# Value products of both key halves in every second step of a fused attention and feed-forward kernel

## The chip, the core and the metric

The kernel runs on one core of one Trainium2 chip. A core has TensorE (PE, matrix products; its weight loads are PEld), VectorE (DVE), ScalarE (ACT), GpSimd (POOL) and SyncE (SP, which here issues transfers). The engines run beside one another and wait for one another through semaphores. The metric is the device time of one execution in microseconds (us); less is better.

## What is computed

The reference, cut to what matters:

```python
xn = _layernorm(x)                     # x: 32 batches x 256 rows x 128
q = _rope(xn @ Wq.T + bq); k = _rope(xn @ Wk.T + bk); v = xn @ Wv.T + bv
# 16 heads of 8 columns each
scores = einsum('bhqd,bhkd->bhqk', q, k) * 8 ** -0.5
attn = softmax(scores)
vals = einsum('bhqk,bhkd->bhqd', attn, v)
x + vals @ Wo.T + bo + ffn(xn)         # ffn: fp8-quantised xn times fp8-quantised weight, plus bias, as bf16
```

## The kernel before

A batch (256 rows) goes through eight steps, s = 0 to 7; a step takes two of the 16 heads. In each step TensorE makes the scores of two heads twice: once with the keys as rows of the output (`score_cols`, into ps_cols, from which the probabilities come) and once with the queries as rows (`score_rows`, into ps_rows, for the row maxima of a batch that lies further ahead: step 3 starts the batch after next). VectorE reduces ps_rows to `maxima`, 128 x 1024 at a time; ScalarE takes the exponential of ps_cols, one head of 128 x 512 at a time, into `probs`. ps_cols has one buffer for each of the two heads of a step, j = 0 and 1, so a step's scores of head j wait for the exponential of the step before (`await_cols`). ps_rows has two buffers in turn.

`sum_values` multiplies the probabilities with the values, two steps behind the scores: four heads (a quad t) at a time, the first key half (kt = 0) in an even step, the second (kt = 1) in the odd step behind it. The finished sums are copied from ps_values by ScalarE (`copy_values`, L660) in step 1 of the next batch.

Everything else of a batch is a side job: TensorE writes the single tile ps_side, and ScalarE or VectorE reads it, before the next job may write it. The tables `EVEN` and `ODD` (L43) set in which step of an even or odd batch each job runs and for which batch: "k0", "k1" (at even batches) and "q0", "q1" (at odd ones) project keys and queries of the pair of batches ahead, ScalarE copies them to `turned`, GpSimd rotates and cuts them into f16 parts (`cut`), SP stores them to a scratch in memory and loads them back as q_stack and k_stack. "v0", "v1" project the values into `v_pad`. "turn_maxima" transposes the maxima, ScalarE copies them to `max_rows`, and SP loads them into q_stack (`load_shift`). "turn_values", "turn_heads" and "out" transpose the sums, divide them (VectorE: `inverse`, `heads`), transpose the heads (ScalarE: `headsT`) and multiply with Wo and the feed-forward weight; VectorE adds the biases (`ffn`, `attn`), GpSimd finishes (`finish`), SP stores.

Each engine has its own program, written out step by step: within a step TensorE does `scores`, `sum_values`, `side_job` (`pe_batch`), ScalarE two exponentials, the copy of the values where due, and its part of the job (`act_batch`), VectorE the maxima, its part of the job, and in step 6 the scaling of the feed-forward input x8 (`dve_batch`). GpSimd in each batch does the cut of q or k, `finish`, `add_bias`, `quantise`. Four batches make a round; rounds 1 to 5 are a loop in the program, the others are written out. Batches -4 to -1 are a lead-in with jobs of their own (`FIRST_JOBS`).

Of the kernel before, what the change touches and what calls it, by code (L numbers as in the profile page):

```python
# [14 lines left out]
BATCH, SEQ, HEADS = 32, 256, 16  # L15
# [14 lines left out]
UNROLL = 4  # L30
# [9 lines left out]

EVEN = {1: ("turn_heads", -2), 2: ("out", -2), 3: ("k0", 4), 4: ("turn_maxima", 1), 5: ("turn_values", -1),  # L43
        6: ("k1", 4)}
ODD = {0: ("v0", 1), 1: ("turn_heads", -2), 2: ("out", -2), 3: ("v1", 1), 4: ("turn_maxima", 1),
       5: ("turn_values", -1), 6: ("q0", 5), 7: ("q1", 5)}


# [12 lines left out]
def job_at(n, k, s):  # L61


    if n is not None and n < 0:
        name, j = FIRST_JOBS.get((n, s), (None, 0))
        return name, j - n
    return (ODD if k % 2 else EVEN).get(s, (None, 0))


def plan_side_jobs():  # L70

    at = {}
    for n in range(-4, BATCH + 2):
        for s in range(8):
            name, ahead = job_at(n, n, s)
            if name and 0 <= n + ahead < BATCH:
                at[name, n + ahead] = len(at)
    return at


def attention_and_ffn(nc, tables, x, wq, bq, wk, bk, wv, bv, wo, bo, wf, bf, out):
    side_at = plan_side_jobs()
    per_round = len(EVEN) * 2 + len(ODD) * 2

# [5 lines left out]
    def batch(it, k):  # L90
        return it * UNROLL + k
# [43 lines left out]
    with ExitStack() as ctx:  # L135
        def sbuf(name, shape, dt):
            return ctx.enter_context(nc.sbuf_tensor(name, shape, dt))

        def psum(name, shape, dt):
            return ctx.enter_context(nc.psum_tensor(name, shape, dt))  # L140

        def sem(name):
            return ctx.enter_context(nc.semaphore(name))
# [54 lines left out]
        probs = sbuf("probs", [P, 8, 2 * SEQ], F32)  # L198
        v_pad = sbuf("v_pad", [P, UNROLL, 2, HEADS, 32], F32)
# [19 lines left out]
        ps_values = psum("ps_values", [P, 2 * SEQ], F32)  # L219
# [47 lines left out]
        probs_ready = sem("probs_ready")  # L267
        values_summed = sem("values_summed")
# [278 lines left out]
        def _(act):  # L547
# [65 lines left out]
            def exponential(it, k, h):  # L613

                if not exists(it, k):
                    return
                done = batch(it, k) * HEADS + h
                if h % 4 == 0:

                    if due(count := batch(it, k) * QUADS + h // 4 - 1):  # L620
                        act.wait_ge(values_summed, count)
                act.wait_ge(cols_scored, done + 1)
                nc.scalar.activation(probs[:, h % 8, :], ps_cols[:, h % 2, :], ACT.Exp, scale=SCALE)\  # L623
                  .then_inc(probs_ready, 1)
# [35 lines left out]
            def copy_values(it, k):  # L660
                if exists(it, k):
                    act.wait_ge(values_summed, batch(it, k) * QUADS + QUADS)

                    if due(count := side("turn_values", it, k - 1)):
                        act.wait_ge(side_written, count)
                    nc.scalar.copy(valuesT[:], ps_values[:]).then_inc(values_copied, 1)  # L666

            def act_batch(it, k):
                for s in range(8):
                    exponential(it, k, 2 * s)  # L670
                    exponential(it, k, 2 * s + 1)
                    if s == 1:
                        copy_values(it, k - 1)
                    if group := group_at(NORM_GROUPS, it, k, s):
                        take_root(group)
                        if GROUP_BUFS <= group + 2 < GROUPS:
                            load_group(group + 2)
                        normalise(group)
                    side_job(it, k, s)
                    if group := group_at(TURN_GROUPS, it, k, s):  # L680
                        copy_group(group)
# [257 lines left out]
        def _(pe):  # L939
            mm = nc.tensor.matmul  # L940
# [14 lines left out]
            for i in range(3):  # L955
                ins = nc.tensor.transpose(ps_side[:, 3 * i:3 * i + 3], bias_rows[:, i + 1, :], ident[0:3, 0:3])
# [69 lines left out]

            def sum_values(it, k, s):

                k, s = (k, s - 2) if s >= 2 else (k - 1, s + 6)
                if not exists(it, k):  # L1030
                    return
                buf, t, kt = k % UNROLL, s // 2, s % 2
                g, e = t // 2, t % 2
                if kt == 0:
                    pe.wait_ge(probs_ready, batch(it, k) * HEADS + 4 * t + 4)
                if s == 0:

                    if due(count := batch(it, k)):
                        pe.wait_ge(values_copied, count)
                    pe.wait_ge(side_read, side("v1", it, k - k % 2))  # L1040
                for j in range(4):
                    h = 4 * t + j
                    ins = mm(ps_values[32 * j:32 * j + 32, g * SEQ:(g + 1) * SEQ], v_pad[:, buf, kt, h, :],  # L1043
                             probs[:, h % 8, kt * SEQ:(kt + 1) * SEQ],
                             start=(e == 0 and kt == 0), stop=(e == 1 and kt == 1))
                if kt == 1:
                    ins.then_inc(values_summed, 1)

            def side_job(it, k, s):
                name, ahead = job(it, k, s)  # L1050
# [115 lines left out]
```

## Time and profile before

| | |
|---|---|
| runs shown | 496.14, 497.95, 499.22 us; median 497.95 us |
| profiled execution | 497.53 us, span of the trace 495.5 us |
| TensorE busy in the span | 426.6 us (86%) |
| VectorE | 417.2 us (84%) |
| ScalarE | 367.7 us (74%) |
| GpSimd | 308.5 us (62%) |
| value products (L1043) | 164.7 us busy, 2048 instructions |
| exponentials (L623) | 278.4 us busy, 512 with a mean of 600 ns |
| row maxima (L859) | 311.7 us busy, 256 with a mean of 1227 ns |
| chain that ended last | PE 48%, DVE 13%, issue 12%, ACT 11%, DMA 5%, POOL 5% |

Busy time on TensorE counts matmuls that overlap one another once, and the end of a matmul is modelled, so the distance from start to start tells more than a duration. A matmul in f32 stands twice in the trace, so a group of four value products shows as x8.

### The profile page before, as it was taken

To read this page: it belongs to the slowest core of one execution; us is meant where nothing else is said; L and a number is where in the kernel's file an instruction comes from. 1 tells how busy PE (TensorE), PEld (TensorE's weight loads), DVE (VectorE), ACT (ScalarE), POOL (GpSimd) and SP (SyncE) were. 2 spreads that over 40 slices of the span, in tenths; PEclk is the share of its full clock that TensorE was granted. 3 is DMA by queue.
4 is the path that set the end of the run, shared out by engine and by line. 5 is a ranking of instruction groups with operands and counts; after the bars stand their busy time and mean duration, and the time that the engine had idled before them with its cause. 6 is when DMAs were issued, how large, how long until landed. Compare 5 with 4: busy or idle time off the path is not lost.

```text
span 495.5 us, 15342 instructions
## 1 busy us (share of the span) xinstructions
PE 426.6 (86%) x5004; PEld 177.7 (36%) x5004; DVE 417.2 (84%) x689; ACT 367.7 (74%) x814; POOL 308.5 (62%) x386
## 2 busy tenths in 40 slices
PE   0453889999999999999999999999999999989994
PEld 0333332334343434343333333333434343434332
DVE  4999797888889888988898988998898989889611
ACT  2555427878888878888888878888787888878881
POOL 4375473677776766677667666766776777722233
PEclk9865556999999999999999999999999999999997
DMA  8435024142414241515142332424142424130010
GB/s 239 132 105 171 2 86 119 65 131 69 131 61 142 70 146 54 159 54 156 57 135 78 116 97 90 123 75 131 62 137 75 139 77 139 56 110 23 25 44 21
DMA packets 82539, 48.34 MB, mean 98 GB/s; under 512 B 4163, under 2 KB 80326, under 8 KB 82502
## 3 DMA queue, kind: packets, MB, share of 16 engines
q1 hardware_dynamic: 74182, 43.67, 28.9%
q10 hardware_dynamic: 8320, 4.19, 3.0%
q8 instruction: 21, 0.34, 0.3%
q14 instruction: 16, 0.13, 0.1%
HBM read 26.09 MB, written 17.30 MB: 88 GB/s over the span
## 4 chain that ended last, share of the span: by engine, by line
PE 48%; DVE 13%; issue 12%; ACT 11%; DMA 5%; POOL 5%; SPq 3%; ACTq 1%; DVEq 0%; POOLq 0%
PE ps_values L1043 15%; PE ps_cols L1012 13%; ACT probs L623 9%; PE ps_side L1062 6%; PE ps_side L1068 4%; PE ps_side L1103 3%; DMA k_stack<-scratch_k 3%; PE ps_side L1080 3%; DMA xg<-in_L_attn_x 2%; DVE maxima L859 2%; DVE stats L710 2%; DVE heads L875 2%; PE ps_side L1097 1%; DVE inverse L869 1%; DVE largest L763 1%
## 5 line engine op out<-in xcount | busy, mean ns | idle before, releaser
L859 DVE TENSOR_REDUCE maxima<-ps_rows 128x4 f16<-128x1024 f32 x256 | 311.7, 1227 | 33.6 <-PE ps_rows L989 30.4
L623 ACT ACTIVATE probs<-ps_cols 128x512 f32<-128x512 f32 x512 | 278.4, 600 | 51.2 <-PE ps_cols L1012 49.3
L1043 PE MATMUL ps_values<-probs,v_pad 128*32 128x256 f32 x2048 | 164.7, 393 | 4.5 <-ACT valuesT L666 1.3
L1012 PE MATMUL ps_cols<-q_stack,k_stack 32*128 32x256 f16 x1024 | 138.8, 275 | 16.9 <-ACT probs L623 6.8
L989 PE MATMUL ps_rows<-k_stack,q_stack 32*128 32x256 f16 x1024 | 138.7, 282 | 2.9 <-ACT xnT L594 2.0
L507 POOL TENSOR_SCALAR x_magic<-x_magic 128x256 f32<-128x256 f32 x32 | 13.0, 407 | 110.8 <-DVE x_magic L909 70.0
L1012 PEld LDWEIGHTS ps_cols<-q_stack,k_stack 32*128 32x128 f16 x1024 | 42.6, 92 | 108.0 <-ACT probs L623 64.6
L1043 PEld LDWEIGHTS ps_values<-probs,v_pad 128*32 128x32 f32 x2048 | 41.3, 108 | 60.7 <-issue 60.0
L470 POOL TENSOR_TENSOR turned<-turned,table 128x512 f32<-128x512 f32 x32 | 40.7, 1273 | 9.1 <-ACT turned L637 8.9
L637 ACT ACTIVATE turned<-ps_side,bias_cols 128x256 f32<-128x256 f32 x64 | 30.4, 474 | 20.7 <-PE ps_side L1062 19.6
L989 PEld LDWEIGHTS ps_rows<-k_stack,q_stack 32*128 32x128 f16 x1024 | 41.5, 93 | 8.8 <-issue 3.4
L476 POOL TENSOR_TENSOR rotated<-turned 128x512 f32<-128x512 f32 x32 | 40.8, 1276 | 2.5
L473 POOL TENSOR_TENSOR turned<-turned,table 128x512 f32<-128x512 f32 x32 | 40.9, 1278 | 0.0
L485 POOL TENSOR_TENSOR parts<-rotated,parts 128x512 f16<-128x512 f32 x32 | 37.1, 1158 | 2.7
L526 POOL TENSOR_TENSOR result<-attn,ffn 128x256 f32<-128x256 f32 x32 | 21.5, 671 | 19.0 <-DVE attn L895 19.0
L894 DVE SCALAR_TENSOR_TENSOR ffn<-ps_side,small,bf_rows 128x256 bf16<-128x256 f32 x32 | 15.5, 484 | 20.7 <-PE ps_side L1106 20.3
L1062 PE MATMUL ps_side<-xc,wqT 128*64 128x256 f32 x128 | 23.7, 452 | 4.6 <-DMA xc<-xnT 2.1
L657 ACT COPY v_pad<-ps_side 128x128 f32<-128x128 f32 x64 | 13.9, 269 | 16.9 <-PE ps_side L1068 16.9
L513 POOL TENSOR_TENSOR x_sum<-x_clipped,x_magic 128x256 f32<-128x256 f32 x32 | 23.2, 726 | 4.7 <-POOL x_clipped L509 0.2
L1062 PE MATMUL ps_side<-xc,wkT 128*64 128x256 f32 x128 | 22.3, 428 | 3.9 <-ACT turned L637 2.0
L447 POOL TENSOR_SCALAR xn<-xg,minus_mean,rstd 128x128 f32<-128x128 f32 x24 | 11.1, 474 | 22.5 <-DVE rstd L748 22.5
L1068 PE MATMUL ps_side<-wvT,xc 128*128 128x128 f32 x128 | 23.8, 311 | 1.4 <-DVE small L881 1.3
(99 smaller groups left out, 461.9 us busy)
## 6 DMA issues: line engine op xcount, KB each, us to landing
q_stack<-scratch_q SPq DMA_DIRECT2D x32, 256.0 KB, 3.5
k_stack<-scratch_k SPq DMA_DIRECT2D x32, 256.0 KB, 3.8
xg<-in_L_attn_x ACTq DMA_DIRECT2D x8, 512.0 KB, 5.4
xc<-xnT SPq DMA_DIRECT2D x16, 256.0 KB, 2.4
scratch_q<-parts SPq DMA_DIRECT2D x16, 256.0 KB, 2.5
scratch_k<-parts SPq DMA_DIRECT2D x16, 256.0 KB, 2.5
x_rows<-in_L_attn_x SPq DMA_DIRECT2D x32, 128.0 KB, 2.1
out<-result SPq DMA_DIRECT2D x32, 128.0 KB, 2.0
```

The costliest lines, as they stand in the source:

```text
L470: g.tensor_tensor(turned[:, c, 1, :].rearrange("p (two w) -> p two w", two=2), q[:, ::-1], table[:, T_SIN:T_SIN + 2 * SEQ].rearrange("p (t ...
L473: g.tensor_tensor(turned[:, c, 2, :].rearrange("p (two w) -> p two w", two=2), q, cos, ALU.mult)\
L476: g.tensor_tensor(rotated[:], turned[:, c, 1, :], turned[:, c, 2, :], ALU.add).then_inc(pool_rotated, 1)
L485: g.tensor_tensor(parts[:, c, :, 1], whole, parts[:, c, :, 0], ALU.subtract).then_inc(low_cut, 1)
L623: nc.scalar.activation(probs[:, h % 8, :], ps_cols[:, h % 2, :], ACT.Exp, scale=SCALE)\
L637: ins = nc.scalar.activation(turned[:, c, 0, two * SEQ:(two + 1) * SEQ], ps_side[:, 0:SEQ], ACT.Identity, bias=bias_cols[:, two, c:c + 1])
L859: v.tensor_reduce(to, ps_rows[u % 2][:], AX.X, ALU.max, negate=True).then_inc(rows_reduced, 1)
L989: ins = mm(ps_rows[u % 2][:, j, half, :], q_stack[rows, buf, t, half * P:(half + 1) * P], k_stack[rows, buf, t, :], start=True, stop=True)
L1012: ins = mm(ps_cols[:, j, kt * SEQ:(kt + 1) * SEQ], k_stack[rows, buf, t, kt * P:(kt + 1) * P], q_stack[rows, buf, t, :], start=True, stop= ...
L1043: ins = mm(ps_values[32 * j:32 * j + 32, g * SEQ:(g + 1) * SEQ], v_pad[:, buf, kt, h, :], probs[:, h % 8, kt * SEQ:(kt + 1) * SEQ], start= ...
L1062: ins = mm(ps_side[b * P // 2:(b + 1) * P // 2, 0:SEQ], w[:, two * P // 2:(two + 1) * P // 2], xc[:, r, b * SEQ:(b + 1) * SEQ], start=True ...
L1068: ins = mm(ps_side[:, i * P:(i + 1) * P], xc[:, r, b * SEQ + i * P:b * SEQ + (i + 1) * P], wvT[:], start=True, stop=True)
```

## The change

The value products of both key halves run one behind the other in the even steps, and odd steps have none. The condition that was asked for at kt == 0 is asked for once per quad, and the semaphore values_summed rises in the even step. `copy_values` moves from step 1 to step 0. In the tables of jobs an even batch has k0 in step 1 (was 3), turn_heads in 2 (was 1), out in 3 (was 2), k1 in 7 (was 6); an odd batch has v1 in step 1 (was 3), turn_heads in 2 (was 1), out in 3 (was 2). The number of instructions that compute is the same.

```diff
-EVEN = {1: ("turn_heads", -2), 2: ("out", -2), 3: ("k0", 4), 4: ("turn_maxima", 1), 5: ("turn_values", -1),
-        6: ("k1", 4)}
-ODD = {0: ("v0", 1), 1: ("turn_heads", -2), 2: ("out", -2), 3: ("v1", 1), 4: ("turn_maxima", 1),
+EVEN = {1: ("k0", 4), 2: ("turn_heads", -2), 3: ("out", -2), 4: ("turn_maxima", 1), 5: ("turn_values", -1),
+        7: ("k1", 4)}
+ODD = {0: ("v0", 1), 1: ("v1", 1), 2: ("turn_heads", -2), 3: ("out", -2), 4: ("turn_maxima", 1),
        5: ("turn_values", -1), 6: ("q0", 5), 7: ("q1", 5)}
...
-                    if s == 1:
+                    if s == 0:
                         copy_values(it, k - 1)
...
             def sum_values(it, k, s):
 
+                if s % 2:
+                    return
...
-                buf, t, kt = k % UNROLL, s // 2, s % 2
+                buf, t = k % UNROLL, s // 2
                 g, e = t // 2, t % 2
-                if kt == 0:
-                    pe.wait_ge(probs_ready, batch(it, k) * HEADS + 4 * t + 4)
+                pe.wait_ge(probs_ready, batch(it, k) * HEADS + 4 * t + 4)
...
-                for j in range(4):
-                    h = 4 * t + j
-                    ins = mm(ps_values[32 * j:32 * j + 32, g * SEQ:(g + 1) * SEQ], v_pad[:, buf, kt, h, :],
-                             probs[:, h % 8, kt * SEQ:(kt + 1) * SEQ],
-                             start=(e == 0 and kt == 0), stop=(e == 1 and kt == 1))
-                if kt == 1:
-                    ins.then_inc(values_summed, 1)
+                for kt in range(2):
+                    for j in range(4):
+                        h = 4 * t + j
+                        ins = mm(ps_values[32 * j:32 * j + 32, g * SEQ:(g + 1) * SEQ], v_pad[:, buf, kt, h, :],
+                                 probs[:, h % 8, kt * SEQ:(kt + 1) * SEQ],
+                                 start=(e == 0 and kt == 0), stop=(e == 1 and kt == 1))
+                ins.then_inc(values_summed, 1)
```

On TensorE, steps 6 and 7 of an odd batch with the two q jobs, before (L1012 and L989 are the scores of step 7, L1043 the values, L1062 the q jobs):

```order
L1043 MATMUL ps_values<-probs,v_pad 32x256 x4
L1062 MATMUL ps_side<-xc,wqT 64x256 x2
L1012 MATMUL ps_cols<-q_stack,k_stack 128x256
L989 MATMUL ps_rows<-k_stack,q_stack 128x256
L1012 MATMUL ps_cols<-q_stack,k_stack 128x256
L989 MATMUL ps_rows<-k_stack,q_stack 128x256
L1012 MATMUL ps_cols<-q_stack,k_stack 128x256
L989 MATMUL ps_rows<-k_stack,q_stack 128x256
L1012 MATMUL ps_cols<-q_stack,k_stack 128x256
L989 MATMUL ps_rows<-k_stack,q_stack 128x256
L1043 MATMUL ps_values<-probs,v_pad 32x256 x4
L1062 MATMUL ps_side<-xc,wqT 64x256 x2
```

The same place on TensorE in the changed kernel (the values are now L1045, the q jobs L1063):

```order
L1045 MATMUL ps_values<-probs,v_pad 32x256 x8
L1063 MATMUL ps_side<-xc,wqT 64x256 x2
L1012 MATMUL ps_cols<-q_stack,k_stack 128x256
L989 MATMUL ps_rows<-k_stack,q_stack 128x256
L1012 MATMUL ps_cols<-q_stack,k_stack 128x256
L989 MATMUL ps_rows<-k_stack,q_stack 128x256
L1012 MATMUL ps_cols<-q_stack,k_stack 128x256
L989 MATMUL ps_rows<-k_stack,q_stack 128x256
L1012 MATMUL ps_cols<-q_stack,k_stack 128x256
L989 MATMUL ps_rows<-k_stack,q_stack 128x256
L1063 MATMUL ps_side<-xc,wqT 64x256 x2
```

Between q0 and q1 only the scores of step 7 are left; the values that stood there come ahead of q0.

On ScalarE, the end of step 1 of an even batch in the loop, before (L623 is an exponential, L662 and L665 the waits of `copy_values`, L666 its copy, L647 the copy of turn_heads):

```order
L623 ACTIVATE probs<-ps_cols 128x512
L622 REGISTER_ALU
L623 ACTIVATE probs<-ps_cols 128x512
L662 ISA
L665 ISA
L666 COPY valuesT<-ps_values 128x512
L631 REGISTER_ALU
L646 REGISTER_ALU
L647 COPY headsT<-ps_side 128x256
```

And steps 0 and 1 of the same batch in the changed kernel (L637 is the copy of the k0 job):

```order
L623 ACTIVATE probs<-ps_cols 128x512
L662 ISA
L665 ISA
L666 COPY valuesT<-ps_values 128x512
L622 REGISTER_ALU
L623 ACTIVATE probs<-ps_cols 128x512
L622 REGISTER_ALU
L623 ACTIVATE probs<-ps_cols 128x512
L631 REGISTER_ALU
L636 ISA
L637 ACTIVATE turned<-ps_side,bias_cols 128x256
```

The copy of the values stands ahead of the exponentials of step 1 instead of behind them, and the copy behind them is that of k0.

## Rows read from the trace of the kernel before

**Rows 1.** Stretches: us, busy us (instructions) per engine, TensorE's clock, DMA share, GB/s

```profile
205.00:230.00 25.00, 23.82 (x304) 9.77 (x308) 22.64 (x28) 20.49 (x46) 17.84 (x22) 1.00 0.32 100
```

**Rows 2.** Timeline of TensorE: start us, us; first scores of three even batches, two step-3 scores

```profile
203.81 0.28 PE L1012 MATMUL ps_cols<-q_stack,k_stack 32*128 32x256 f16 x1
...
229.34 0.28 PE L1012 MATMUL ps_cols<-q_stack,k_stack 32*128 32x256 f16 x1
...
234.37 0.28 PE L1012 MATMUL ps_cols<-q_stack,k_stack 32*128 32x256 f16 x1
...
255.44 0.28 PE L1012 MATMUL ps_cols<-q_stack,k_stack 32*128 32x256 f16 x1
...
260.17 0.28 PE L1012 MATMUL ps_cols<-q_stack,k_stack 32*128 32x256 f16 x1
```

**Rows 3.** Timeline of TensorE within the pair that starts at 203.81

```profile
204.94 0.28 PE L1012 MATMUL ps_cols<-q_stack,k_stack 32*128 32x256 f16 x1
...
205.75 0.64 PE L1043 MATMUL ps_values<-probs,v_pad 128*32 128x256 f32 x8
206.32 0.44 PE L1097 MATMUL ps_side<-table,heads 128*128 128x128 f32 x2
206.69 0.28 PE L1012 MATMUL ps_cols<-q_stack,k_stack 32*128 32x256 f16 x1
...
207.78 0.71 PE L1103 MATMUL ps_side<-woT,headsT 128*128 128x128 f32 x4
...
208.54 0.28 PE L1012 MATMUL ps_cols<-q_stack,k_stack 32*128 32x256 f16 x1
...
208.87 0.64 PE L1043 MATMUL ps_values<-probs,v_pad 128*32 128x256 f32 x8
...
214.27 0.65 PE L1062 MATMUL ps_side<-xc,wkT 128*64 128x256 f32 x4
214.85 0.28 PE L1012 MATMUL ps_cols<-q_stack,k_stack 32*128 32x256 f16 x1
...
217.36 0.71 PE L1068 MATMUL ps_side<-wvT,xc 128*128 128x128 f32 x4
218.00 0.28 PE L1012 MATMUL ps_cols<-q_stack,k_stack 32*128 32x256 f16 x1
```

**Rows 4.** Timeline of ScalarE in the same pair

```profile
204.30 2.15 ACT L623 ACTIVATE probs<-ps_cols 128x512 f32<-128x512 f32 x4
206.53 0.59 ACT L666 COPY valuesT<-ps_values 128x512 f32<-128x512 f32 x1
207.01 0.38 ACT L647 COPY headsT<-ps_side 128x256 f32<-128x256 f32 x1
...
208.96 1.09 ACT L623 ACTIVATE probs<-ps_cols 128x512 f32<-128x512 f32 x2 [0.58 <-PE ps_cols L1012]
...
214.97 0.47 ACT L637 ACTIVATE turned<-ps_side,bias_cols 128x256 f32<-128x256 f32 x1 [0.26 <-PE ps_side L1062]
215.34 2.15 ACT L623 ACTIVATE probs<-ps_cols 128x512 f32<-128x512 f32 x4
```

**Rows 5.** Timeline at the end of the run: weight loads of two value groups and behind

```profile
483.48 0.59 PEld L1043 LDWEIGHTS ps_values<-probs,v_pad 128*32 128x32 f32 x16 [0.60 <-ACT probs L623]
...
484.48 0.20 PEld L1097 LDWEIGHTS ps_side<-table,heads 128*128 128x128 f32 x2 [0.41 <-issue]
```

**Rows 6.** Groups by line and shape, 150 to 420 us: count, busy us, mean ns, idle

```profile
L1073 PE MATMUL ps_side<-ident,maxima 128*16 128x128 f16 x42 | 5.8, 219 | 0.0
```

**Rows 7.** Timelines of VectorE and SP, and the page's DMA issues (KB, us to landing)

```profile
215.64 0.29 DVE L909 TENSOR_SCALAR x_magic<-x_scaled 128x256 int32<-128x256 int32 x1
...
224.69 0.58 SPq L353 DMA_DIRECT2D scratch_k<-parts  x1
...
230.70 0.47 SPq L372 DMA_DIRECT2D k_stack<-scratch_k  x1
...
k_stack<-scratch_k SPq DMA_DIRECT2D x32, 256.0 KB, 3.8
```

## The prediction

> **What bounds the kernel now.** I read the busy table of one stretch in mid-run first. [rows 1] In 25 us TensorE is busy 23.82, VectorE 22.64, ScalarE 20.49 and GpSimd 17.84, at a granted clock of 1.00 (2.4 GHz). Three engines are nearly full and none quite, so what counts is who hands to whom. Next I read TensorE's timeline for the length of a pair of batches, the unit in which the order repeats. [rows 2] The first scores of an even batch start at 203.81, 229.34 and 255.44: 25.53 us, and 26.10 us for the pair in which the program's loop turns. The 0.57 us of the turn stays in every second pair, whatever this change does. The kernel has 16 pairs.
>
> Inside a pair the timeline gives the price of each piece on TensorE, always start to next start. [rows 3] Scores of a step take 0.33 (208.54 to 208.87). A group of value products takes 0.57 (205.75 to 206.32). `turn_heads` takes 0.37 (206.32 to 206.69), `out` 0.76 (207.78 to 208.54), a q or k job 0.58 (214.27 to 214.85), a v job 0.64 (217.36 to 218.00).
>
> Then ScalarE. [rows 4] The exponential of a step starts 0.42 after its scores (208.54 to 208.96). Two exponentials last 1.09 together and one lasts 0.60 (the mean of the table above), so the second starts 0.49 after the first. The next step's scores of the same head of the two start 0.64 after the exponential (204.30 to 204.94): ps_cols has one buffer for each of the two heads of a step. That is a ring between two engines, and everything below hangs on it.
>
> **The saving.** Two value groups behind one another are seen once, at the end of the run. [rows 5] There 16 weight loads start at 483.48 and the next job loads at 484.48: 1.00 us for the merged pair, where two separate groups take 1.14. That is 0.14 for every two steps, 8 times in a pair: 1.12 us of TensorE. The upper bound of the merged price is 1.14 (no saving). The lower bound is this 1.00, since the row has them with nothing between.
>
> **What the ring makes of it.** Take two steps as a unit. From the start of the merged values in an even step to the scores of the odd step TensorE has no wait: 1.00 plus the even step's job. The odd step then holds scores and a job, and the even step's scores must wait for the exponential of the odd step's second head. From the odd step's scores to the next merged values that needs at least 0.42 + 0.49 + 0.64 + 0.33 = 1.88 us, while TensorE's own work there is 0.33 + 0.33 and a job of about 0.6, so 1.26. Before the change the 0.57 of values in that odd step filled this wait; now TensorE stands. The values have moved to where ScalarE in turn stands, since in the even step 1.00 to 1.64 passes before any new scores come.
>
> Even steps, in a pair: 8 x 1.00, `turn_heads` twice 0.37, `turn_maxima` twice 0.22 (its one matmul's mean, an estimate of its place in the row), one v job 0.64 and one q job 0.58. [rows 3, 6] Together 10.40.
>
> Odd steps: 8 x 1.88 = 15.04. Two of them are longer. In the even batch's step 1 ScalarE must first copy the finished values (`copy_values`, moved from s == 1 to s == 0). Before, the copy starts 0.78 after the values (205.75 to 206.53) with a group of 0.57; with 1.00 it starts 1.21 after, and 0.48 later the next operation follows (206.53 to 207.01). [rows 3, 4] So the exponential starts 1.69 after the values and 0.69 after the scores in place of 0.42: 0.27 more. In the odd batch's step 7 the q0 copy comes first: 0.70 from job to copy (214.27 to 214.97) and 0.37 to the next exponential (214.97 to 215.34) is 1.07 after q0, and the scores stand 0.58 after q0: 0.49 in place of 0.42, so 0.07 more. Sum 15.38.
>
> A pair comes to 10.40 + 15.38 = 25.78 us against 25.53, so +0.25, and 16 x 0.25 = 4.0 us. From the profiled execution's 497.53 us (span 495.5) this gives 501.5 us. That execution lies 0.4 us under the median of the runs shown, 497.95.
>
> **The edits that I cost at nothing, and their cover.** `out` in step 3 now follows `turn_heads` with only scores between. `turn_heads` lasts 0.44, the hand-over is 0.05, the copy lasts 0.38, the hand-over again 0.05: 0.92, while `turn_heads` and the scores give 0.70, so `out` waits 0.22. [rows 3, 4] 0.33 + 0.22 + 0.76 + 0.33 = 1.64 is still under 1.88, so the ring covers it. q1 waits for q0's copy: 0.70 + 0.47 + 0.05 = 1.22 against 0.58 + 0.33 = 0.91, so 0.31, covered likewise (0.33 + 0.31 + 0.58 + 0.33 = 1.55). Without that cover these waits, twice 0.22 and 0.31, cost 0.75 a pair. k1 goes from step 6 to 7, which frees it from waiting for the heads on VectorE; GpSimd takes it up only after the quantisation that starts at VectorE's step 6, so its later copy is hidden. v1 goes from step 3 to 1, which lets the next xc load start earlier; nothing waits for that. `out` one step later delays the result's store, which SP reaches only after the shift loads. VectorE has 25.00 - 22.64 = 2.36 us to spare in 25 [rows 1]; bursts may make it late somewhere, for which I take nothing, with 0.3 us a pair as the upper bound (about the largest addition above).
>
> **Rivals.**
>
> Faster: the ring leaves more room than I give it, and the saved 1.12 us come through. Against it speaks a second ring, through memory. [rows 7] VectorE's masked exponent of x8 in step 6 ends at 215.64 + 0.29 = 215.93, GpSimd quantises and cuts k, SP starts the scratch store at 224.69, then the four shift loads, and the k stack's load at 230.70; it lands a median 3.8 us later, at about 234.5, and the step 3 that needs it starts at 234.37. So nothing is spare there. That step 3 recurs from 208.54 to 234.37 and to 260.17, each 25.8 us [rows 2, 3], and 18.4 of it is GpSimd, SP and DMA work that the change leaves alone. Only its steps 3 to 6 on TensorE can shorten, by two merged pairs, 0.28: 497.53 - 16 x 0.28 = 493.1 us. With the store's chain out of the way it would be 497.53 - 16 x 1.12 = 479.6, which I hold for out of reach. The point from which it decides: pairs under 25.5 us.
> The Trainium skill (TensorEngine Tiling (Array Packing), Key Properties) says that a change of the tiling mode, though not of the tile, drains TensorE. By that rule the scores (32 rows), the values (32 columns) and the jobs each cost a drain, one of six in two steps goes away, and the kernel would be faster by what such a drain costs. The 0.14 above is what the trace shows of it; the rule says nothing against the ring.
>
> No change that can be measured: pair 25.53 to 25.6, because the stack's ring already sets 25.8 over two pairs and hides a difference of 0.25: 497.5 us.
>
> Slower by more: the uncovered waits come on top of the ring, because the jobs' copies and the exponentials queue on one ScalarE: 25.78 + 0.75 = 26.53 a pair, so 497.53 + 16 x 1.00 = 513.5 us. For it speaks that ScalarE and TensorE then idle in turns and each late copy shifts both. Should the merged price be 1.14 as well, 8 x 0.14 more a pair would add 18 us; the end-of-run row speaks against that.
>
> **How the numbers follow.** Forecast (between 499 and 506) 0.42; no change 0.22; faster by the ring 0.16; slower by the waits 0.20. Predicted time 501.5 us. The range from 492 to 513 takes in the faster case as far as the stack's ring allows and the slower one almost whole; the forecast alone would have 498 to 506. What a measurement of this kernel can tell from no change is about 1%, so 493 and 503. Of the faster case, whose 493.1 moves with the stack's landing, 0.13 is put under 493. Above 503 lie the slower case and some half of the forecast's upper part, 0.39. The rest, 0.48, is within 1%.
>
> **What the changed profile would show.** Right: TensorE's busy time down by some 18 us (16 x 1.12), the merged group 1.00 us; TensorE's weight loads of ps_cols waiting for the exponentials for longer than before, nearly always in even steps; ScalarE's waits for ps_cols longer, in odd steps; a pair at 25.7 to 25.9 and 0.57 more where the loop turns. Wrong: if the merged group is 1.14, or if odd steps run under 1.88 us from scores to values, the sum falls with them. If the stack's load becomes the last releaser of step 3 in every pair, the ring of the second rival decides. If waits for headsT, for the q0 copy or for v_pad each stand among the long ones while waits for the exponentials do not grow, the slower rival holds.

## The result, and the profile after

The changed kernel takes 506.12 us (median of 4 runs, 503.94 to 509.42), the kernel before in the same comparison 497.04 us. The ratio is 1.0185 with a 95% interval from 1.0115 to 1.0255: slower, by some 1 to 2.5%. The profiled execution is the one of 503.94 us, the fastest of the four, with a span of 502.1 us; before it was 497.53 us and 495.5 us. So the traces have 6.6 us to explain, of which the prediction had 4.0, while the medians are 9.1 us apart.

First the steps of the prediction in mid-run. The stretch that answers to [rows 1] (the columns are those of that group):

```profile
205.00:230.00 25.00, 23.00 (x304) 10.53 (x300) 22.04 (x29) 20.54 (x46) 17.76 (x21) 1.00 0.34 105
```

TensorE has lost 0.8 us of busy time in 25 at the same granted clock of 1.00 and VectorE 0.6; ScalarE and GpSimd are within 0.1. The timeline of TensorE in the changed kernel (start us, us; in brackets the idle time and what ended it), which answers to [rows 3]:

```profile
205.56 1.07 PE L1045 MATMUL ps_values<-probs,v_pad 128*32 128x256 f32 x16
206.56 0.28 PE L1012 MATMUL ps_cols<-q_stack,k_stack 32*128 32x256 f16 x1
...
207.91 0.28 PE L1012 MATMUL ps_cols<-q_stack,k_stack 32*128 32x256 f16 x1 [0.36 <-ACT probs L623]
...
208.72 1.07 PE L1045 MATMUL ps_values<-probs,v_pad 128*32 128x256 f32 x16
209.72 0.44 PE L1098 MATMUL ps_side<-table,heads 128*128 128x128 f32 x2
210.09 0.28 PE L1012 MATMUL ps_cols<-q_stack,k_stack 32*128 32x256 f16 x1
...
210.74 0.68 PE L1104 MATMUL ps_side<-woT,headsT 128*128 128x128 f32 x4 [0.24 <-ACT headsT L647]
...
212.01 1.07 PE L1045 MATMUL ps_values<-probs,v_pad 128*32 128x256 f32 x16
```

The merged group takes 1.00 (205.56 to 206.56). The odd step from scores to the next values takes 1.92 (210.09 to 212.01), and 2.16 in step 1, where the copy of the values stands ahead (206.56 to 208.72). `out` waits 0.24 for headsT. The prediction had 1.00, 1.88, 2.15 and 0.22.

ScalarE in the same place, against [rows 4]:

```profile
205.42 1.10 ACT L623 ACTIVATE probs<-ps_cols 128x512 f32<-128x512 f32 x2
206.77 0.59 ACT L666 COPY valuesT<-ps_values 128x512 f32<-128x512 f32 x1 [0.25 <-PE ps_values L1045]
207.25 1.09 ACT L623 ACTIVATE probs<-ps_cols 128x512 f32<-128x512 f32 x2
...
210.27 0.37 ACT L647 COPY headsT<-ps_side 128x256 f32<-128x256 f32 x1 [0.59 <-PE ps_side L1098]
```

The copy of the values starts 1.21 behind the merged group (205.56 to 206.77) and the exponential 0.69 behind its scores (206.56 to 207.25), both as forecast. SP, against [rows 7]:

```profile
252.27 0.56 SPq L353 DMA_DIRECT2D scratch_k<-parts  x1
...
258.11 0.41 SPq L372 DMA_DIRECT2D k_stack<-scratch_k  x1
```

From the store to the stack's load it is 5.84 us, before 6.01 (224.69 to 230.70): this part of the ring is as it was.

Then where the time went. VectorE masks the exponent of x8 once in every batch, in step 6 (L909), so this line is a clock that both kernels share. Batches 1, 29, 30 and 31, in the kernel before:

```profile
98.92 0.29 DVE L909 TENSOR_SCALAR x_magic<-x_scaled 128x256 int32<-128x256 int32 x1
...
460.20 0.29 DVE L909 TENSOR_SCALAR x_magic<-x_scaled 128x256 int32<-128x256 int32 x1
...
470.58 0.29 DVE L909 TENSOR_SCALAR x_magic<-x_scaled 128x256 int32<-128x256 int32 x1
...
482.00 0.29 DVE L909 TENSOR_SCALAR x_magic<-x_scaled 128x256 int32<-128x256 int32 x1
```

and in the changed kernel:

```profile
100.58 0.29 DVE L909 TENSOR_SCALAR x_magic<-x_scaled 128x256 int32<-128x256 int32 x1
...
461.66 0.29 DVE L909 TENSOR_SCALAR x_magic<-x_scaled 128x256 int32<-128x256 int32 x1
...
472.23 0.29 DVE L909 TENSOR_SCALAR x_magic<-x_scaled 128x256 int32<-128x256 int32 x1
...
486.70 0.29 DVE L909 TENSOR_SCALAR x_magic<-x_scaled 128x256 int32<-128x256 int32 x1
```

| stretch | before | after | difference |
|---|---|---|---|
| to batch 1 | 98.92 | 100.58 | +1.66 |
| batch 1 to batch 29 (14 pairs) | 361.28 | 361.08 | -0.20 |
| batch 29 to batch 30 | 10.38 | 10.57 | +0.19 |
| batch 30 to the span's end | 24.92 | 29.87 | +4.95 |

The 14 pairs of the middle, where the prediction put its loss, are equal. The time went into the tail. Its windows in the changed kernel (same columns):

```profile
474.00:476.00 2.00, 1.98 (x24) 0.68 (x24) 0.00 (x0) 1.58 (x4) 1.19 (x2) 1.00 0.60 174
476.00:477.00 1.00, 0.06 (x2) 0.00 (x1) 0.00 (x0) 1.00 (x3) 0.00 (x0) 1.00 0.00 0
...
477.50:478.00 0.50, 0.50 (x6) 0.09 (x9) 0.00 (x0) 0.50 (x1) 0.00 (x0) 0.50 0.00 0
478.00:484.00 6.00, 6.00 (x45) 2.80 (x48) 0.82 (x2) 3.06 (x7) 0.65 (x2) 0.50 0.01 3
...
484.50:485.00 0.50, 0.50 (x9) 0.23 (x6) 0.00 (x0) 0.01 (x1) 0.21 (x1) 1.00 0.00 0
```

and the same tail on TensorE's timeline:

```profile
473.95 0.79 PE L1012 MATMUL ps_cols<-q_stack,k_stack 32*128 32x256 f16 x4 [0.77 <-ACT probs L623]
...
475.67 0.39 PE L1012 MATMUL ps_cols<-q_stack,k_stack 32*128 32x256 f16 x4
477.03 0.99 PE L1012 MATMUL ps_cols<-q_stack,k_stack 32*128 32x256 f16 x4 [0.97 <-ACT probs L623]
477.95 1.93 PE L1045 MATMUL ps_values<-probs,v_pad 128*32 128x256 f32 x16
...
489.01 1.07 PE L1045 MATMUL ps_values<-probs,v_pad 128*32 128x256 f32 x16 [1.17 <-ACT probs L623]
```

From batch 30, step 3 on there is no batch ahead whose rows could be scored. An odd step then has only the four products of ps_cols (x4 here, f16), no value products, and at most a side job. Step 7 of batch 30 and step 1 of batch 31 (475.67) have not even that, since the jobs that the new table puts there (k1, v1) are for batches ahead that do not exist. The scores of the step behind each wait long for the exponentials: 0.77, then 0.97. Behind these the granted clock falls to 0.50 (1.2 GHz) from 477.5 to 484 although TensorE is then busy all the time, and a value group takes 1.93 in place of 1.07. The kernel before has value products in those steps, and in its tail the clock is still at 1.00 shortly ahead of its end:

```profile
486.00:488.00 2.00, 1.02 (x9) 0.60 (x7) 0.84 (x3) 0.00 (x0) 0.70 (x2) 1.00 0.00 0
488.00:490.00 2.00, 0.66 (x2) 0.29 (x2) 0.76 (x2) 0.37 (x1) 0.65 (x1) 0.67 0.22 66
```

Two profiled executions below, e6 (508.6 us) and e8 (505.96), fell in a slower state; of them only the middle, at a granted clock of 1.00, is read.

### The profile page after: what moved, and what is told of

It is laid out like the page before. It is cut to its first block, busy times and chain, and to the rows that moved or that the text cites. A ratio compares the mean times of both kernels' runs of the same rounds, so it can differ in the third digit from the quotient of the medians.

```text
span 502.1 us, 15342 instructions
## 1 busy us (share of the span) xinstructions
PE 419.1 (83%) x5004; PEld 194.9 (39%) x5004; DVE 412.8 (82%) x689; ACT 372.1 (74%) x814; POOL 307.7 (61%) x386
## 4 chain that ended last, share of the span: by engine, by line
PE 55%; ACT 13%; issue 9%; DVE 8%; DMA 5%; POOL 5%; SPq 4%; ACTq 1%; POOLq 0%; DVEq 0%
PE ps_values L1045 22%; PE ps_cols L1012 15%; ACT probs L623 7%; PE ps_side L1104 4%; PE ps_side L1069 4%; PE ps_side L1063 4%; DMA k_stack<-scratch_k 2%; PE ps_side L1098 2%; DVE maxima L859 2%; ACT headsT L647 2%; DVE stats L710 1%; DMA bf_rows<-in_L_ffn_bias 1%; DVE largest L763 1%; SPq L383 1%; PE ps_rows L989 1%
## 5 line engine op out<-in xcount | busy, mean ns | idle before, releaser
L623 ACT ACTIVATE probs<-ps_cols 128x512 f32<-128x512 f32 x512 | 279.9, 604 | 28.9 <-PE ps_cols L1012 25.5
L1012 PE MATMUL ps_cols<-q_stack,k_stack 32*128 32x256 f16 x1024 | 146.6, 276 | 21.1 <-ACT probs L623 14.4
L989 PE MATMUL ps_rows<-k_stack,q_stack 32*128 32x256 f16 x1024 | 145.8, 280 | 4.3 <-DVE maxima L859 2.3
L1045 PE MATMUL ps_values<-probs,v_pad 128*32 128x256 f32 x2048 | 140.3, 392 | 1.2 <-ACT probs L623 1.2
L1012 PEld LDWEIGHTS ps_cols<-q_stack,k_stack 32*128 32x128 f16 x1024 | 44.5, 92 | 115.2 <-ACT probs L623 61.8
L1045 PEld LDWEIGHTS ps_values<-probs,v_pad 128*32 128x32 f32 x2048 | 54.1, 110 | 52.2 <-issue 28.4
L989 PEld LDWEIGHTS ps_rows<-k_stack,q_stack 32*128 32x128 f16 x1024 | 43.5, 93 | 9.1 <-DVE maxima L859 4.5
L637 ACT ACTIVATE turned<-ps_side,bias_cols 128x256 f32<-128x256 f32 x64 | 30.7, 480 | 21.0 <-PE ps_side L1063 21.0
L647 ACT COPY headsT<-ps_side 128x256 f32<-128x256 f32 x32 | 11.9, 373 | 24.0 <-PE ps_side L1098 24.0
L1104 PE MATMUL ps_side<-woT,headsT 128*128 128x128 f32 x128 | 23.4, 309 | 6.7 <-ACT headsT L647 6.5
L1063 PE MATMUL ps_side<-xc,wqT 128*64 128x256 f32 x128 | 23.5, 449 | 6.3 <-ACT turned L637 4.9
```

The costliest lines, as they stand in the source:

```text
L989: ins = mm(ps_rows[u % 2][:, j, half, :], q_stack[rows, buf, t, half * P:(half + 1) * P], k_stack[rows, buf, t, :], start=True, stop=True)
L1012: ins = mm(ps_cols[:, j, kt * SEQ:(kt + 1) * SEQ], k_stack[rows, buf, t, kt * P:(kt + 1) * P], q_stack[rows, buf, t, :], start=True, stop= ...
L1063: ins = mm(ps_side[b * P // 2:(b + 1) * P // 2, 0:SEQ], w[:, two * P // 2:(two + 1) * P // 2], xc[:, r, b * SEQ:(b + 1) * SEQ], start=True ...
L1104: mm(ps_side[:, half * P:(half + 1) * P], headsT[:, half * P:(half + 1) * P], woT[:], start=True, stop=True)
```

## The experiments

Two theories stood against each other. By the prediction each of 16 pairs loses 0.25 us to the ring between TensorE and ScalarE. By the theory of the ends the middle costs nothing and the tail everything, because the merged order leaves it too thin.

**e1: fill the tail.** Score products that nobody reads, into the row buffers, where the row scores have run out.

```diff
                 if not exists(it, ka):
+                    if exists(it, k) and batch(it, ka) >= BATCH:
+                        head = 2 * ((s + 1) % 2) + j
...
+                        mm(ps_rows[u % 2][:, j, half, :], q_stack[rows, k % UNROLL, s // 2, half * P:(half + 1) * P],
+                           k_stack[rows, k % UNROLL, s // 2, :], start=True, stop=True)
                     return
```

> The changed kernel with four more score products per step in the last eleven or so steps (batch 30 from step 3 on), where the row scores have run out: they rewrite the row-score buffers with products that nobody reads, so TensorE has in the tail the same eight score products per step as in the steady state. Theory of the ends: the changed kernel lost about 5 us after batch 30 because TensorE's granted clock fell to 0.50 there; with the filling it stays at 1.00, step 6 of batch 31 comes about 11.5 us after that of batch 30 instead of 14.5, and the whole falls by 3 to 5 us to about 501 to 503 (about 0.5 to 1.0% above the kernel before instead of 1.9%). Theory of the prediction (0.25 us lost in each of 16 pairs): the tail is not where the time went; the extra products cost 0 to 2 us and the kernel stays at 505 to 508.

Measured: 500.75 us, ratio to the kernel before 1.009 (1.006 to 1.012). Windows of its tail, and the value group at the place where the clock had fallen:

```profile
472.00:476.00 4.00, 2.54 (x44) 0.92 (x40) 0.00 (x0) 3.14 (x6) 2.20 (x4) 1.00 0.35 99
476.00:486.00 10.00, 8.24 (x116) 3.86 (x120) 2.15 (x6) 7.45 (x15) 3.16 (x6) 1.00 0.05 15
```

```profile
476.99 1.07 PE L1052 MATMUL ps_values<-probs,v_pad 128*32 128x256 f32 x16
```

The waits for the exponentials are still there (0.76 and 0.96), but the clock stays at 1.00 until 490. Batch 30 to the end takes 26.25 us (step 6 of batch 30 at 471.45, span 497.7). The added work made the kernel faster (1.009 in place of 1.0185, with intervals that just touch). Between these traces 29.87 - 26.25 = 3.62 us of the tail's loss go with the clock, and 26.25 - 24.92 = 1.33 us are left for the order itself. Of these 0.56 are seen in one row: the last merged group waits 1.16 for the exponentials there and 1.17 in the changed kernel, and 0.60 before [rows 5].

The Trainium skill (TensorE: Matmul & The Clock Gate, Part 1: The HAM clock gate) says that the throttled state is the default and activity releases it. The trace agrees: the same waits with the row buffers' products around them leave the granted clock at 1.00, without them it is 0.50. In the changed kernel the release came only at 484, behind 6 us of unbroken work.

**e2 and e11: the old order at the ends.** Batches named by the two bounds run in the old order (values in each step, the old table); in e2 the first three and the last ones, in e11 only from batch 28 on.

```diff
+FIRST_NEW, LAST_NEW = 3, 28
...
+    if old_order(n):
+        return (OLD_ODD if k % 2 else OLD_EVEN).get(s, (None, 0))
     return (ODD if k % 2 else EVEN).get(s, (None, 0))
...
-                if s % 2:
+                if s % 2 and not old:
                     return
```

> The changed order for batches 3 to 27 only; batches 0 to 2 and 28 on are stepped through as in the kernel before (values of one key half in every step, copy of the values in step 1, the old table of side jobs); the lead-in table is that of the changed kernel. Theory of the ends: the steady pairs of both kernels are equal in length (361.1 and 361.3 us from batch 1 to batch 29), so this kernel comes within 2.5 us of the kernel before, 497 to 500. Theory of the prediction: 12 of the 16 pairs keep the 0.25 us each, so it is 3 us slower than before plus whatever the joints cost, 500 to 503, and the 28 batches between the ends take 3 us longer than before.

> The changed order up to batch 27, the old one from batch 28 on (value products in every step of the tail). The start is that of the changed kernel. Theory of the ends: the tail's 5 us come back and the start's loss of 1.7 us, at a granted clock of 0.50, stays: 497.5 to 500.5, batch 1 near 100.6, batch 30 to 31 at 11.4 instead of 14.5. Theory of the prediction (0.25 us in each pair): 14 pairs keep it and the total is 501 to 506.

Measured: e2 495.91 us, ratio 1.0004 (0.9973 to 1.0034); e11 497.89 us, ratio 1.0001 (0.9974 to 1.0028). The middle of e2 runs in pairs of 25.75, as the changed kernel's, and costs nothing; its total is a little under the 497 to 500 of the ends' theory. Batch 30 to the end takes 24.9 and 24.6 us. So the tail alone accounts for the loss in the medians; the start's 1.66 us, expected to stay in e11, do not show in its median, though its profiled execution has batch 1 even later, at 102.58. The point at which batch 1 comes moves by more than 2 us between kernels with the same start (100.25 in e1, 102.58 in e11), so that row of the table is not settled as an effect of the change. Nor is it settled why e1's median stays 0.9% over the kernel before, some 4 us, when its tail is only 1.33 us longer.

**e3 and e4: one half of the change each.** e3 merges the values and keeps the old table of jobs; e4 has the new table and one value group in each step.

```diff
-EVEN = {1: ("k0", 4), 2: ("turn_heads", -2), 3: ("out", -2), 4: ("turn_maxima", 1), 5: ("turn_values", -1),
-        7: ("k1", 4)}
+EVEN = {1: ("turn_heads", -2), 2: ("out", -2), 3: ("k0", 4), 4: ("turn_maxima", 1), 5: ("turn_values", -1),
+        6: ("k1", 4)}
```

That is e3 against the changed kernel, with the odd table likewise; e4 is the kernel before with the new tables.

> Only the value products of both key halves merged into every second step, and the copy of the values moved to step 0 with them; the table of side jobs is that of the kernel before. Theory of the ends: merging leaves odd steps with nothing but score products and a side job; the tail's odd steps, which have no row scores, become too thin, so the granted clock falls there with this part alone, the tail is 3 to 5 us longer than before and the steady pairs are equal to within 0.1 us or longer where an old side job (out in step 2, say) falls into a step that now also holds a merged group. Theory of the prediction: the merged group saves 1.12 us a pair on TensorE, and what gives it back is the ring of scores, exponentials and values, which is the same here: pairs of 25.8, total 500 to 505; were the moved jobs what costs, this kernel would be at 493 to 497.

> Only the new table of side jobs (with its lead-in); the value products stay one key half per step, with the copy in step 1, as before. Theory of the ends: the tail keeps value products in every step, so the granted clock holds as long as before and the end costs nothing: 496 to 500, and the lead-in shows whether its 1.7 us come from the table or from the merged group at the slow clock. Theory of the prediction: without the merged group's 1.12 us a pair there is nothing to pay for the odd steps' ring; the new table alone puts out one step later behind the heads' turn and changes pairs by no more than 0.3 us (the waits it covers): 497 to 502.

Measured: e3 520.29 us, ratio 1.0485 (1.0454 to 1.0516); e4 496.07 us, ratio 1.0002 (0.9969 to 1.0036). The marker in e3, two batches apart:

```profile
208.34 0.29 DVE L909 TENSOR_SCALAR x_magic<-x_scaled 128x256 int32<-128x256 int32 x1
...
235.51 0.29 DVE L909 TENSOR_SCALAR x_magic<-x_scaled 128x256 int32<-128x256 int32 x1
```

A pair of 27.17 (27.4 in the next). `out` now stands in step 2 behind a merged group, and the job behind it waits 0.57 for `attn` on VectorE, twice in the pair from 249.29; why the other steps are longer was not followed. Both theories missed: the prediction's had 500 to 505, and that of the ends, which named the direction, had the clock fall in the tail by this part alone, where it stays at 1.00 to 505 of 517.5. The old table still has a job in step 1 of batch 31, and the step behind it waits 0.60:

```profile
493.74 0.44 PE L1098 MATMUL ps_side<-table,heads 128*128 128x128 f32 x2
494.78 0.79 PE L1012 MATMUL ps_cols<-q_stack,k_stack 32*128 32x256 f16 x4 [0.60 <-ACT probs L623]
```

Waits of 0.77 stand in this tail too (485.83, 491.69, 498.42), so one such wait by itself does not bring the clock down; in the changed kernel the next one is 0.97, behind the step that holds four products and no job. That this is what decides was not tried apart.

So the moved jobs are no side matter. With the merged values they are worth about 1.5 us a pair; alone, in e4, they are worth nothing (a mean pair of 25.76, batch 30 to the end 24.9 us, the clock at 1.00 to 484). And in these traces the early fall of the clock comes only with both halves of the change.

**e5 and e9: half of each merged group.** What bounds the pair? e5 issues 8 of the 16 products and leaves half of the values out; e9 also has the stacks' loads ahead on SP's queue (the edit of e6).

```diff
-                for kt in range(2):
+                for kt in range(1):
```

> The changed kernel with only the first key half in each merged value group, 8 products of 16 (so the attention's values are half left out): 8 times 0.5 us, or 4.0 us a pair, less on TensorE, nothing else moved. What bounds the pair of 25.75 us? Theory of the ring between TensorE and ScalarE (the prediction): even steps fall by 0.5 each, the pair to what VectorE or ScalarE need, 22 to 23.5 us, and the whole to 455 to 475. Theory of the ring through memory (x8, GpSimd, the stores and loads of the stacks, step 3): TensorE's work was not the bound, pairs stay at 25.5 to 25.8, only the ends shorten, and the whole stays above 495.

> The half value groups again (8 products of 16, the attention's values half left out), now with the stack loads ahead of the row load and the store on the sync engine's queue. With the half groups alone step 3 waited about 1.6 us a pair for the k stack's load, the granted clock fell to 0.50 behind such waits, and the mean pair stayed at 25.8; the one pair of the middle without the wait, at clock 1.00, was 23.96. Theory that the ring through memory, and the clock behind its wait, took the place of TensorE's work: with the loads earlier most pairs are 23.5 to 24.5 at a granted clock of 1.00, batch 1 to batch 29 takes 330 to 345, the whole 470 to 485. Theory that something else holds 25.8 (or that less work lowers the clock by itself): pairs stay at 25.5 to 26, total above 495.

Measured: e5 504.13 us, ratio 1.0134 (1.0086 to 1.0181). A half group takes 0.57 (258.76 to 259.33) in place of 1.00, so a pair has 3.4 us of work less (4.0 were expected), and still the kernel is slower than the one before. The 455 to 475 of the prediction's theory missed. Windows of two of its pairs, cut at the marker, and what TensorE waited for in the first:

```profile
254.54:281.05 26.51, 23.25 (x244) 9.94 (x244) 22.79 (x29) 21.22 (x47) 18.18 (x22) 0.87 0.33 102
...
385.33:409.29 23.96, 21.88 (x246) 9.21 (x248) 22.64 (x29) 21.43 (x47) 18.12 (x22) 1.00 0.36 111
```

```profile
261.32 0.39 PE L1012 MATMUL ps_cols<-q_stack,k_stack 32*128 32x256 f16 x1 [1.55 <-DMA k_stack<-scratch_k]
```

In seven of the eight pairs from 202.66 to 409.29 step 3 waits so for the k stack's load, 1.48 to 1.85 us, the granted clock falls in the wait or behind it (in this pair to 0.50 at 261, before the wait is over, and until 267), and the pair is 25.7 to 26.8. The eighth has no such wait, stays at clock 1.00 and takes 23.96. With the loads earlier, e9 takes 484.65 us, ratio 0.9704 (0.9629 to 0.978), with most pairs at 24.15 to 24.2 and a clock of 0.99 over 150 to 420 us; its tail runs at 0.50. Expected were 470 to 485 and 23.5 to 24.5. So the ring through memory stands right behind the other one, as the prediction had it, and a wait on it costs twice: once as a wait, once by the clock.

**e6: the stacks' loads earlier, alone.**

```diff
                     load_shift(it, k)
-                    load_x(it, k - 1)
-                    store_result(it, k - 3)
                     load_stacks(it, k + 2)
                     load_stacks(it, k + 3)
+                    load_x(it, k - 1)
+                    store_result(it, k - 3)
```

> The changed kernel; on the sync engine's queue the loads of the two stacks stand ahead of the row load and the result's store, which are issued behind them instead. That frees the ring through memory by 1 to 2 us in each pair. Theory of the TensorE/ScalarE ring: no change in the steady pairs (25.75), total 503 to 507; only the one pair of 26.1 at batch 10 loses its 0.35. Theory of the ring through memory: pairs fall by up to 1 us each until the next bound, total 490 to 500.

Measured: 499.84 us, ratio 1.0042 (1.0011 to 1.0072). The pairs stay at 25.75 and 25.76 (only the one of 26.10, from 229.79 on, falls to 25.76). So in the changed kernel the ring through memory is not what sets the pair. The total is 3 us under what that theory expected; its runs go from 495.75 to 508.6, and why was not followed.

**e10: shorter exponentials.** On top of e6 each exponential covers 256 of 512 columns; the other half of the probabilities is left at zero.

```diff
-                nc.scalar.activation(probs[:, h % 8, :], ps_cols[:, h % 2, :], ACT.Exp, scale=SCALE)\
+                nc.scalar.activation(probs[:, h % 8, 0:SEQ], ps_cols[:, h % 2, 0:SEQ], ACT.Exp, scale=SCALE)\
```

> The changed kernel with the stack loads earlier on the sync engine's queue and each exponential over 256 of its 512 columns (the second key half of the probabilities is left at zero; a GpSimd fill of it is added at the start). TensorE's work is the same. Theory of the ring between TensorE and ScalarE (odd steps need 1.88 us because the even step's scores wait for the second exponential): each exponential is 0.2 to 0.3 shorter, an odd step 0.2 to 0.5, and the pair falls from 25.75 by 1.5 to 2.5 us to 23.2 to 24.3; total 465 to 485. Theory that TensorE's own instructions bound the pair: no change, 25.6 to 25.8, total 497 to 505.

Measured: 475.19 us, ratio 0.9574 (0.9509 to 0.9638). The exponential's mean falls from 605 to 385 ns, the pair from 25.75 to 24.46. TensorE's work is the same, so the pair of the changed kernel is set by the ring of scores and exponentials and not by TensorE's own instructions. The fall of 1.3 is under the expected 1.5 to 2.5, since another wait takes the place, 14.5 us in 15 waits over the run, one of them:

```profile
231.30 0.28 PE L1013 MATMUL ps_cols<-q_stack,k_stack 32*128 32x256 f16 x1 [1.10 <-DMA q_stack<-max_rows]
```

**e7 and e8: the loop written out,** in the kernel before and in the changed one.

```diff
-        with engine.Fori(1, ROUNDS - 2) as it:
+        for it in range(1, ROUNDS - 2):
             body(it)
```

> The kernel before with the loop over the rounds written out, so that the program's loop does not turn. In the kernel before pairs alternate 25.47 and 26.17. Theory that the turn costs 0.57 to 0.7 in every second pair (the prediction): all pairs become 25.47 and batch 1 to batch 29 takes 3 to 4 us less than 361.28; the kernel is 0.5 to 0.8% faster, 493 to 495, and its pairs are 0.28 shorter than those of the changed kernel. Theory that a longer ring sets 25.8 over two pairs and the turn lies in its slack: the mean pair stays at 25.7 to 25.8, total unchanged within 1 us.

> The changed kernel with the loop over the rounds written out. Its pairs show no turn (25.75 each). Theory that the turn is hidden in the changed kernel's waits for the exponentials: pairs stay at 25.75, total 503 to 507. Theory of the prediction that the turn stays in every second pair as a cost: 2.5 to 3.5 us less, 500 to 503.

Measured: e7 492.71 us, ratio 0.9933 (0.9907 to 0.9959); e8 503.83 us, ratio 1.0114 (1.0075 to 1.0154). In e7 batch 1 to batch 29 takes 355.18 us, 6.1 less than before, where 3 to 4 were expected: the loop costs something in the pairs without a turn too. The marker in e7, every second batch:

```profile
202.32 0.29 DVE L909 TENSOR_SCALAR x_magic<-x_scaled 128x256 int32<-128x256 int32 x1
...
227.62 0.29 DVE L909 TENSOR_SCALAR x_magic<-x_scaled 128x256 int32<-128x256 int32 x1
```

and in e8:

```profile
206.28 0.29 DVE L909 TENSOR_SCALAR x_magic<-x_scaled 128x256 int32<-128x256 int32 x1
...
231.80 0.29 DVE L909 TENSOR_SCALAR x_magic<-x_scaled 128x256 int32<-128x256 int32 x1
```

| length of a pair, us | with the loop | written out | the loop costs, in two pairs |
|---|---|---|---|
| before | 25.47 and 26.17 in turn | 25.30 | 1.04 |
| changed | 25.75, twice | 25.52 | 0.46 |

Each figure stands for most pairs of the middle. Without the loop the change costs 0.22 a pair, close to the prediction's 0.25. With it, it costs nothing, because the loop is 0.29 a pair cheaper to the changed order. Where the loop turns, in step 0 of an even batch, the trace shows a reason. In the changed kernel, once with the turn and once without (TensorE, from q1 on):

```profile
230.01 0.65 PE L1063 MATMUL ps_side<-xc,wqT 128*64 128x256 f32 x4 [0.33 <-ACT turned L637]
230.88 0.28 PE L1012 MATMUL ps_cols<-q_stack,k_stack 32*128 32x256 f16 x1 [0.22 <-issue]
...
231.31 1.07 PE L1045 MATMUL ps_values<-probs,v_pad 128*32 128x256 f32 x16
...
256.11 0.65 PE L1063 MATMUL ps_side<-xc,wqT 128*64 128x256 f32 x4 [0.33 <-ACT turned L637]
256.69 0.28 PE L1012 MATMUL ps_cols<-q_stack,k_stack 32*128 32x256 f16 x1
...
257.08 0.28 PE L1012 MATMUL ps_cols<-q_stack,k_stack 32*128 32x256 f16 x1
...
257.40 0.85 PE L1045 MATMUL ps_values<-probs,v_pad 128*32 128x256 f32 x12
```

The turn holds the scores of the first head back by 0.29 (0.87 behind q1 in place of 0.58), and the values still start 1.30 behind q1 in place of 1.29. Without the turn the second head's weights wait 0.28 for an exponential (257.08); with it there is no such wait, so the turn lies in it. In the kernel before the turn comes through: from the values of step 0 to the next scores it takes 0.75 with the turn and 0.59 without (229.88 to 230.63, 255.98 to 256.57), another 0.15 follows a step later and some 0.2 in step 3. The loop costs the changed kernel another 0.23 in each pair, whether it turns there or not. Step by step it stands in the odd steps, which add up to 15.59 with the loop and to 15.35 without (e8, the pair from 233.24); what it is there was not tried apart. The theory that the turn is hidden expected 25.75 for e8; that much it missed.

**e12: a version from what the runs showed.** The new table with one value group a step (e4), the loop written out (e7) and the stacks' loads earlier (e6).

> A version that may beat both: one value group per step as in the kernel before, the new table of side jobs, the loop written out, and the stack loads earlier on the sync engine's queue. The table alone gave 25.76 a pair with the loop, where the ring through memory shows in the chain of waits. Theory that the loop's turn and the ring through memory are what is left: pairs of 25.0 to 25.3, total 486 to 492. Theory that the exponentials' ring sets the pair as in the unrolled kernel before: 25.3 a pair, 491 to 493.

Measured: 491.17 us, ratio 0.9843 (0.9808 to 0.9877); pairs of 25.36, the tail at clock 1.00 until 480. It beats both kernels. Against e7, which has pairs of 25.30 and nearly the same span (490.2 and 490.5), neither the table nor the loads earlier show a gain of their own in the middle; the unrolling is what is shown to help.

## Why the prediction was right and wrong

The time of 501.5 us was forecast with a range from 492 to 513, with 0.48 for within 1% and 0.39 for slower. The result, slower by 1.85%, lies in the range, 4.6 us over the forecast in the median and 2.4 us in the profiled execution. That the numbers lie so near is luck: the 4.0 us that the middle was to lose did not come, and 5.0 us in the tail, for which the sum had nothing, did.

- **The merged group at 1.00, and the ring.** The mechanism is as forecast, the pair's sum in part by luck. The odd steps of the pair from 205.56 to 231.31 add up to 15.59 (forecast 15.38), the even ones to 10.16 (forecast 10.40), the pair to 25.75 (forecast 25.78). The even steps are short by `turn_maxima`, put at 0.22 and measured at 0.09 and 0.10; the odd ones are as forecast without the loop (15.35 in e8) and 0.24 longer with it. The two errors cancel. e10 shows that the ring of scores and exponentials sets it, e6 that the ring through memory does not, and e5 that the latter stands close behind.
- **The covered waits.** As forecast: `out` 0.24 (0.22), q1 0.33 (0.31), hidden in the ring. The rival of 26.53 a pair did not come.
- **"The 0.57 us of the turn stays in every second pair, whatever this change does."** This step failed, and it turned the sum of the middle from +4.0 to about zero. The ring that was to cost 0.25 a pair leaves TensorE a wait ahead of the scores of the even steps, and the turn falls into one of these. The prediction priced `out` and q1 as covered by that wait and did not ask the same of the turn. e7 and e8 give the terms: 25.52 against 25.30 without the loop; with it 25.75 against a mean of 25.82. The announced sign for it, 0.57 more where the loop turns, is not there.
- **16 equal pairs, and nothing for the ends.** The second step that failed. The sum took the run as 16 times a mid-run pair. The last pair has no row scores; there the odd steps are almost empty after the change, the waits grow to 0.77 and 0.97 and the granted clock falls to 0.50. By e1 that costs 3.6 us, and the order at full clock another 1.3; with the old tail the whole loss goes (e11). Why e1 still lies some 4 us over the kernel before, and why e6, which keeps the changed tail, lies only 0.4% over it, stays open.
- **Signs that misled.** TensorE's busy time was to fall by 18 us and fell by 7.5 (426.6 to 419.1), of which some is the tail at the lower clock; in 150 to 420 us it fell by 6.7 (255.84 to 249.13), 0.64 a pair and not 1.12. The weight loads' waits for the exponentials were to grow and went from 64.6 to 61.8 us over the run. On the page's row of the ps_cols products themselves the idle time that exponentials ended grew from 6.8 to 14.4. ScalarE's waits for ps_cols were to grow and fell, from 49.3 us to 25.5, while its waits for the turned heads rose from 4.2 to 24.0:

```profile
L623 ACT ACTIVATE probs<-ps_cols 128x512 f32<-128x512 f32 x512 | 279.9, 604 | 28.9 <-PE ps_cols L1012 25.5
...
L647 ACT COPY headsT<-ps_side 128x256 f32<-128x256 f32 x32 | 11.9, 373 | 24.0 <-PE ps_side L1098 24.0
```

ScalarE now stands in front of the side jobs' copies, headsT first of all, and less in front of the exponentials: the idle time sits before whatever instruction comes next in its order. By the prediction's own sign (waits for headsT among the long ones, those for exponentials not grown) this spoke for the slower rival, which the pair of 25.75 rules out.

## What to carry to other kernels

A wait that a change brings can cover what else delays the same engine at the same place, a loop's turn too: when a new wait is priced, ask of every delay near it whether it still costs. Price the start and the tail by themselves, with the work that is missing there; a leaner steady state can be a tail that lets the clock fall. Where TensorE idles in pieces and its granted clock falls with them, removing its work can cost time (e5) and useless work can save it (e1).

## What was not expected of the hardware

The granted clock fell to 0.50 not behind one long pause but behind waits of 0.77 and 0.97 us with thin steps between (busy 0.06 of the 1.00 us from 476), and stayed there from 477.5 to 484 with TensorE busy throughout. In e3 waits of up to 0.77 left it at 1.00, so such a wait does not bring it down by itself. In e5 it fell again and again in mid-run, in or behind waits of 1.48 to 1.85 us for the k stack, and what the halved value products had saved was lost again. The loop costs the kernel before about 0.5 us a pair, and writing it out alone makes it 0.67% faster.
